# A hand-ordered attention and convolution kernel: its engines' steps put in another order

**Profiler page.** How to read it: one execution, slowest core, us unless ns; L and a number is a source line. 1 busy time by engine, 2 the same in 40 slices (tenths; PEclk the granted TensorE clock), 3 DMA queues, 4 the chain that set the end, 5 groups by cost and what they waited for, 6 DMA issues and landing times.

```text
span 346.6 us, 6558 instructions
## 1 busy us (share of the span) xinstructions
PE 314.0 (91%) x2736; PEld 151.2 (44%) x2736; DVE 265.3 (77%) x506; ACT 166.6 (48%) x290; POOL 23.1 (7%) x30
## 2 busy tenths in 40 slices
PE   7999997999899999999999899999998779887995
PEld 5555632342447436433543345453343354433431
DVE  6879548745499876897997698869877999769654
ACT  1157055645631496358332587075606781364320
POOL 2320100000003100001000200010000001000000
PEclk9999569999999999999999999999999999999999
DMA  8670000000000013000000430000030130013006
GB/s 213 201 195 8 2 0 0 3 0 2 1 2 0 2 34 73 0 2 0 2 3 0 123 74 2 2 0 2 0 94 0 34 71 2 2 35 71 2 0 182
DMA packets 6090, 12.45 MB, mean 36 GB/s; under 512 B 2094, under 2 KB 2734, under 8 KB 5934
## 3 DMA queue, kind: packets, MB, share of 16 engines
q1 hardware_dynamic: 5548, 11.97, 13.2%
q10 hardware_dynamic: 514, 0.08, 0.2%
HBM read 5.32 MB, written 3.15 MB: 24 GB/s over the span
## 4 chain that ended last, share of the span: by engine, by line
PE 62%; DVE 17%; ACT 13%; issue 3%; DMA 3%; SPq 1%; POOL 0%; ACTq 0%; DVEq 0%; POOLq 0%
PE psB L522 9%; ACT pT L2235 5%; DVE cx L1751 5%; PE psR L522 4%; PE psR L901 4%; PE psO L707 4%; PE psA L522 3%; PE psA L698 3%; PE psO L522 3%; PE psS L522 2%; PE psA L676 2%; DMA up<-up 2%; PE psB L1011 2%; PE psA L901 2%; DVE nmp L1611 2%
## 5 line engine op out<-in xcount | busy, mean ns | idle before, releaser
L1762 DVE SCALAR_TENSOR_TENSOR dd<-spp,wt,dd 112x1024 f32<-112x1024 f32 x32 | 41.1, 1283 | 2.6 <-ACT dd L2348 1.9
L1751 DVE SCALAR_TENSOR_TENSOR cx<-cpA,dw2w,cx 128x1024 f32<-128x1024 f32 x32 | 40.9, 1277 | 0.1
L2235 ACT ACTIVATE pT<-psA 128x1024 f32<-128x1024 f32 x24 | 24.6, 1023 | 19.3 <-PE psA L698 16.8
L707 PE MATMUL psO<-pT,vt 128*64 128x512 f32 x96 | 25.0, 610 | 0.4
L1611 DVE TENSOR_REDUCE nmp<-psA 128x2 f32<-128x1024 f32 x16 | 19.6, 1224 | 7.6 <-PE psA L676 7.4
L1751 DVE SCALAR_TENSOR_TENSOR cx<-cpB,dw2w,cx 128x512 f32<-128x512 f32 x32 | 23.7, 742 | 0.1
L901 PE MATMUL psR<-up,wb 128*32 128x256 f32 (+1 forms) x336 | 21.3, 383 | 0.8 <-DMA up<-up 0.8
L1512 DVE BATCH_NORM_STATS2 st<-x 128x6 f32<-128x512 f32 x24 | 16.0, 686 | 0.2
L698 PE MATMUL psA<-qs,ks 50*128 50x512 f32 x48 | 12.3, 508 | 2.4 <-ACT pT L2235 0.9
L901 PEld LDWEIGHTS psR<-up,wb 128*32 128x32 f32 (+1 forms) x336 | 9.7, 109 | 9.4 <-issue 2.8
L2595 POOL TENSOR_TENSOR gr<-gvar,mhalf 128x2 f32<-128x2 f32 x8 | 5.6, 696 | 117.1 <-DVE gvar L1554 117.1
(11 more groups left out here) (466 smaller groups left out, 699.5 us busy)
## 6 DMA issues: line engine op xcount, KB each, us to landing
up<-up SPq DMA_DIRECT2D x12, 200.0 KB, 3.1
out_dram<-x SPq DMA_DIRECT2D x8, 256.0 KB, 2.2
x<-x_dram SPq DMA_DIRECT2D x3, 512.0 KB, 7.5
wt<-params_dram SPq DMA_DIRECT2D x1, 1151.5 KB, 8.7
tp<-tp SPq DMA_DIRECT2D x8, 136.0 KB, 2.4
x<-x_dram SPq DMA_DIRECT2D x8, 128.0 KB, 5.3
out_dram<-x SPq DMA_DIRECT2D x8, 128.0 KB, 2.4
x<-x_dram SPq DMA_DIRECT2D x1, 320.0 KB, 4.6
```

Source lines behind the costliest of these rows:

```text
L707: last = mm(s.o_ps[rows(n), :], s.vt[:, t, :], s.pT[t % 2][:, n * HB:(n + 1) * HB], start=(t == 0), stop=(t == NKT - 1))
L1751: v.scalar_tensor_tensor(acc, img, dw2w[:, blk, tap:tap + 1], acc, ALU.mult, ALU.add).then_inc(cv_s.of(c), 1)
L1762: v.scalar_tensor_tensor(acc, t.spp[:, dy:dy + HH, dx:dx + WW], par("w_spdw")[:, tap:tap + 1], acc, ALU.mult, ALU.add).then_inc(dv_s.of(c), 1)
L2235: a(s.pT[t % 2][:], s.scoreT_ps[:], ACT.Exp).then_inc(ex_s.of(b), 1)
```

**Timings so far.**

- median of 3 runs: 350.88 us
- the runs: 344.01, 350.88, 352.38 us
- span of the profiled execution: 346.6 us
- busy, TensorE / VectorE / ScalarE / GpSimd: 314.0 / 265.3 / 166.6 / 23.1 us
- TensorE's weight loads (beside the matmuls): 151.2 us
- HBM read and written: 5.32 and 3.15 MB

**Task.**

```python
# block 1 (L0): group norm, then
x_attn, x_skip = x[:, :48], x[:, 48:]
xn  = layernorm over the 48 channels of x_attn
q, k, v = batch-normed w_qkv @ xn            # 16, 16 and 48 channels, 1024 pixels
out = v @ softmax(q.T k / 4).T               # 1024 x 1024 scores
y   = batch-normed w_proj @ relu([out, x_skip])
x   = x + y

# block 2 (L1): group norm, then
q, k, v = qkv_w @ x                          # 192 channels each, 8 heads of 24
attn = softmax(l2norm(q) l2norm(k).T * temperature)   # 24 x 24 per head
attened = attn @ v
conv_x  = 3x3 depthwise(1x1(v))
t   = cp_in 1x1(attened)                     # 32 channels
ci1 = 1x1(mean of t);  ci2 = 1x1(7x7 dilated depthwise(3x3 depthwise(t)))
channel_map = cp_out 1x1(t * ci1 * ci2)
x1, x2 = 3x3 depthwise(sp_in 1x1(conv_x))
spatial = sp_out 1x1(gelu(x1) * x2)
out = proj((attened + channel_map) * sigmoid(spatial) + conv_x * sigmoid(mean of channel_map))
x   = x + out
```

**Patch.** The lists of calls of TensorE, VectorE, ScalarE and GpSimd are put in another order. No step is added, removed or altered: each engine issues the same instructions with the same waits and signals. SyncE's list stays as it was, with one load and the final waits moved into functions of their own and a loop of two written out; by that all lines behind it are 6 higher in the kernel after (L1609 becomes L1615). The diff moves some 700 lines; its beginning, for TensorE:

```diff
             warm_up(3)
+            setup_ln()
+            first_means()
             warm_up(4)
             warm_up(5)
             warm_up(6)
-            first_means()
+            center(0)
             keep_warm()
...
             score_rows(0, 0)
+            score_rows(0, 1)
+            setup2()
+            center(1)
+            score_rows(0, 2)
+            score_rows(0, 3)
...
+            score_rows(0, 7)
+            rstd_rows(1)
+            setup2_proj()
+            max_rows(0)
+            q_product(1)
+            k_product(1)
+            fill_values(0)
+            v_product(1)
+            scores_t(0, 0)
```

VectorE's beginning, and its part around image 3's block 2:

```diff
             setup_zeros()
+            setup_slot1()
             first_stats(0)
             first_stats(1)
             setup_ln()
             first_moments()
-            group_matrices()
+            setup_marks()
             first_group()
             channel_stats(0, 0, 0)
+            first_shift()
+            normed1_half()
             channel_stats(0, 0, 1)
             channel_stats(0, 0, 2)
-            first_shift()
-            normed1_half()
+            setup_qkv()
+            group_matrices()
...
             moments(1, 3)
+            pad_t(2)
             group_stats(1, 3)
-            copy_wmc(2)
+            sp_conv(2, 0)
             group_shift(1, 3)
             normed(3)
-            pad_t(2)
-            sp_conv(2, 0)
-            ci1_scale(2)
             sp_conv(2, 1)
             sp_conv(2, 2)
+            ci1_scale(2)
```

More of the change, by code:

```diff
@@ L448, in load_params1, with load_params2, all_stored @@
                 sp.dma_start(wt[:, 0:N1], params[:, 0:N1]).then_inc(s_w1, 16)
+            def load_params2():
+                sp.dma_start(wt[:, N1:N2], params[:, N1:N2]).then_inc(s_w2, 16)
+            def all_stored():
+                for b in range(B):
+                    sp.wait_ge(s_out[b], 16 * 4)
             def load_blocks():
@@ L491, in _ @@
             load_x(1)
-            sp.dma_start(wt[:, N1:N2], params[:, N1:N2]).then_inc(s_w2, 16)
+            load_params2()
             load_blocks()
-            for i in range(2, B):
-                load_x(i)
+            load_x(2)
+            load_x(3)
             load_biases()
@@ L508, in _ @@
             store(3)
-            for b in range(B):
-                sp.wait_ge(s_out[b], 16 * 4)
+            all_stored()
         @block.tensor
@@ L1055, in _ @@
             keep_warm()
-            v_product(0)
-            score_rows(0, 0)
+            setup_bias()
+            group_means(0, 0)
+            q_product(0)
+            k_product(0)
+            group_means(0, 1)
+            v_product(0)
+            keep_warm()
+            keep_warm()
+            keep_warm()
+            keep_warm()
+            keep_warm()
+            score_rows(0, 0)
+            score_rows(0, 1)
[3 more added lines that the diff above has]
+            score_rows(0, 3)
             fill_values(0)
-            keep_warm()
+            pixel_var(1)
+            score_rows(0, 4)
+            score_rows(0, 5)
             fill_values(0)
[L1061 to L1065, removed]
+            score_rows(0, 6)
+            score_rows(0, 7)
[7 more added lines that the diff above has]
+            scores_t(0, 0)
             fill_values(0)
             fill_values(0)
[L1068 to L1079, removed]
             score_rows(1, 0)
-            scores_t(0, 0)
             score_rows(1, 1)
@@ L1222, in _ @@
             proj2_last(0)
-            center(3)
+            rstd_rows(3)
+            group_means(1, 2)
+            t_product(1)
             sp_in_a(1)
-            pixel_var(3)
-            t_product(1)
-            group_means(1, 2)
             sp_in_b(1)
-            rstd_rows(3)
+            q_product(3)
             ci1_product(1)
             conv1_a(2)
-            q_product(3)
             conv1_b(2)
             ci2a(1)
+            k_product(3)
+            transpose_x(2, 0)
             conv1_last(2)
-            transpose_x(2, 0)
-            k_product(3)
+            v_product(3)
             transpose_x(2, 1)
             transpose_x(2, 2)
-            v_product(3)
+            score_rows(3, 0)
             gram_x(2)
-            score_rows(3, 0)
+            score_rows(3, 1)
             ci2b(1, 0)
             ci2b(1, 1)
-            score_rows(3, 1)
             ci2b(1, 2)
@@ L1271, in _ @@
             pv(3, 1)
-            k_scaled(2)
+            attended_last_b(1)
             scores_t(3, 3)
+            divided_attn(2)
             pv(3, 2)
+            scores_t(3, 4)
             pv(3, 3)
-            scores_t(3, 4)
-            attended_last_b(1)
+            t_head(2)
             scores_t(3, 5)
@@ L1836, in _ @@
             split_max(0)
-            setup2_c()
             layer_norm(1)
+            group_shift(0, 0)
             setup2_d()
@@ L1970, in _ @@
             merge(0, 2)
-            group_stats(0, 3)
-            group_shift(0, 3)
             block1_out(2, 0)
             channel_stats(1, 2, 0)
+            pixel_var(3)
+            block1_out(2, 1)
+            channel_stats(1, 2, 1)
+            channel_stats(1, 2, 2)
             result(0, 0)
             result(0, 1)
+            moments(1, 2)
             result(0, 2)
-            channel_stats(1, 2, 1)
-            block1_out(2, 1)
-            channel_stats(1, 2, 2)
-            pixel_var(3)
-            moments(1, 2)
+            conv2(1, 15)
             group_stats(1, 2)
```

505 lines of the change are left out of this document (247 added, 258 removed).

**Estimate beforehand.** TensorE, busy for 314.0 of 346.6 us, was taken as the bound, through idle pieces and clock. Terms -3.2 - 5.4 - 2.3 - 0 - 3.2 = -14.1 give span 332.5, plus 4.2 around it 337 us; range 331 to 348.

**Effect.** New time over old: 0.9906, so faster.

The changed kernel takes 340.45 us (median of eight executions, 339.98 to 345.09), the kernel before 344.22 (342.76 to 352.38): a ratio of 0.9906, 95% interval 0.9883 to 0.993. It is faster by 1%, within the 2% that count as no change. Forecast were 337 us and 4%. Executions of the kernel before differ by TensorE's clock: of 57 whose granted clock was listed, 37 had 0.992 to 1.00 and took 342.6 to 345.1 us, 20 had 0.959 to 0.984 and took 346.3 to 353.4. The ratios here rest on the executions within 1.5% of the fastest of their kernel. Of the changed kernel's eight, none had more than 0.965.

The account below looks back on a forecast made before the run.

Parts of the forecast that it names:

- rival 1: Half clock returns between row_max(0,0) and row_max(1,0), everything else holds: 5.2 us come back, 342 us; chance 0.26.
- sign of being wrong: Wrong if row_max(1,0) comes after 48 us at a full clock, or if the middle takes more than 184 us.
- The base: Whole kernel: profiled span of 346.6 us taken as an execution like the median one, with 4.2 us around it.
- row_max(0,0) to row_max(1,0): Image 0's maxima and what follows: 18.1 us instead of 23.5, -5.4, with setup2 moved forward and TensorE at 2.4 GHz.
- the fast end: From row_max(0,0) to row_max(1,0): TensorE at 2.4 GHz, -5.4 us; with 35 to 48 us at 1.2 GHz only -0.2.
- Start: Program start to row_max(0,0): 24.6 us instead of 27.80, -3.2; bounds -3.5 and -2.4.
- the bound of -2.4: Up to row_max(0,0): gain of only 2.4 us if TensorE's clock rises some 3 us later.
- the walk: New order stepped through stage by stage, with old-trace durations and 0.1 us per handover.
- Attention: Images 0 and 1, row_max(1,0) to conv1_a(0): two TensorE waits of 1.1 us for exps removed, -2.3; bounds 0 and -3.5.
- Middle: conv1_a(0) to conv1_a(3): TensorE's waits 10.2 us against 11.0, counted as 0; bounds -2 and +2.
- End: conv1_a(3) to the end: TensorE's waits up to ci2b(3,0) 6.5 us instead of 9.7, -3.2; bounds 0 and -4.2.
- the prediction's chain: Chain of latencies from conv1_a(3): ci2b(3,0) comes 46.7 us after it instead of 50.9, -4.2.

Follow-up runs that it names:

- second profile of before: The kernel before, unchanged, profiled a second time: 343.38 us, of which the span is 341.2, at a clock of 1.00.
- together: Kernel after without four start fillers, with conv1_a(3) and its norms ahead of image 2's steps, and ten fillers, most in TensorE's waits: 332.93 us, ratio 0.9689.
- 21 fillers: Kernel after with 21 more TensorE fillers: 6 among image 0's scores, 4 around norms(0), 7 ahead of conv1_a(3), 4 ahead of ci2b(3,0): 336.75 us, ratio 0.979.
- conv1_a(3) ahead: Kernel after with image 3's norms and conv1_a(3) put back ahead of image 2's steps such as pad_t(2) and sp_conv(2,0), no instruction added: 337.43 us, ratio 0.9822.
- the execution of 760 us: One of four executions of the kernel after with 21 more TensorE fillers, left out of its ratio: 760 us, TensorE busy for 746.6 us.

**Why the prediction was wrong.**

The time, 340.45, lies within the range given, but the change is a quarter of the one forecast, and the 337 came out too low on a base that was too high. That rival 1's 342 is close to the time is luck: it had one fall of the clock on the base of 346.6 us, and there are four on a base of 341.2. Neither sign of being wrong that the prediction named came about (row_max(1,0) at 47.7 us with the clock low, the middle 177.7). Step by step, with the second profile of before as the base (all in us; the fifth column is what a changed order reached in that stage, with the clock held from row_max(0,0) on and its fillers paid; the last is after against before):

| stage | forecast change | before, full clock | after | new order, clock held | measured change |
|---|---|---|---|---|---|
| to row_max(0,0) | -3.2 | 27.75 | 26.7 | 25.0 (together) | -1.1 |
| to row_max(1,0) | -5.4 | 18.15 | 21.0 | 18.3 (together) | +2.8 |
| to conv1_a(0) | -2.3 | 35.4 | 33.1 | 33.1 | -2.3 |
| to conv1_a(3) | 0 | 179.5 | 177.7 | 177.5 (21 fillers) | -1.8 |
| to the end | -3.2 | 80.4 | 80.2 | 75.9 (21 fillers) | -0.2 |
| sum | -14.1 | 341.2 | 338.7 | | -2.5 |

**The base: the step that failed first.** "The profiled span lies 4.2 us under the median, so I take it as an execution like the median one with 4.2 us around its span, and the sum is made against 346.6." The first profile was one of the executions with 13 us at half clock, about 348.7 us with the 2.2 around it. The prediction saw the half clock, priced it at 6.4 us (5.4 measured) and even read the 344 us execution as one without it. Then it booked the same 5.4 as a gain of the new order. In 37 of 57 executions the old order does not pay it; 25 of these had a clock of 0.992 to 0.995, so at most a short low stretch, and took 343.8 to 345.1 us, the other 12 342.6 to 344.1.

**row_max(0,0) to row_max(1,0).** The rival "the half clock returns" came true: 6.9 us at half clock. At full clock the new order wins nothing in this stage (18.3 us in the run with everything together, 18.15 in the kernel before): what follows the last maximum's start takes 8.8 us instead of 9.8, but the maxima, with setup2's copies and two fillers among them, take 9.6 instead of 8.4. The prediction's reason for taking the fast end, a thin stretch of 6 us instead of 7.5, did not hold: the stretch ahead of the fall was 8.8 us long (26.7 to 35.5).

**Start.** Measured -1.1, outside the bounds of -2.4 to -3.5. TensorE's matmuls got fast some 3.4 us later, as the bound of -2.4 allowed: the fillers' 0.25 us a matmul are there from 11.56 us on instead of 8.18, and center(0) took 1.97 us instead of the 1.07 of the old order (the granted clock is listed as 1.00 all the while). What the walk missed are the four fillers behind it, 2.0 us, which keep pixel_var(0) waiting with its data there. Without them the gain is 2.7, near the forecast.

**Attention.** Right, in the mechanism too: -2.3 both. The two waits of 1.1 us for exps are gone, and TensorE idles for 0.9 us there now where it idled for 3.5.

**Middle.** Forecast 0 with bounds of 2 either way, measured -1.8. The 6.6 us from proj1_last(3) to conv1_a(3), which were to become 7.75, became 8.4: conv1_a(3) waits for the group norm behind pad_t(2) and sp_conv(2,0), as the prediction said. The prediction counted this as 1 us of waiting. It did not ask what a gap of 4.7 us with 0.9 us of work does to the clock.

**End.** The mechanism was right and larger than forecast: with the clock held, conv1_a(3) to ci2b(3,0) takes 46.3 us, where the prediction's chain gave 46.7, its term of -3.2 gave 47.7, and the old order had 50.9. How the gain splits between middle and end hangs on where conv1_a(3) stands: in the run with everything together the two take 174.8 and 48.8 us, here 177.5 and 46.3, nearly the same sum. The kernel after gives 2.6 of these 4.6 back through the fall at 257.5, and 1.7 more, behind ci2b(3,0), through the one at 308.4. By the Trainium skill, "TensorE: Matmul & The Clock Gate", section "HAM oscillation — how this bites in real kernels", the work behind a gap starts at the slow clock; the trace agrees here (0.9 us of work in 4.7, then a mean clock of 0.51). The prediction weighed this rule for the one place where the old trace showed it, and not for the new gaps that its own walk had found.

So much of the gain went to the clock: 4.3 us at the end, won back by fillers; 2.7 at image 0's scores (18.3 us in the run with everything together, clock held by two fillers, instead of 21.0); about 1.4 at norms(0), where conv1_a(0) to conv1_a(3) takes 176.2 us with conv1_a(3) ahead alone and 174.8 with everything, its two fillers behind head_scores(0) among it. Four fillers around norms(0) cost as much as they won. What decides in a single execution whether the old order's clock falls at 35 us was not found: the same program did both.

**What to carry to other kernels.**

Before a stage's time is booked as the gain of a reordering, look at the granted clock of that stretch in more than one execution, and sum against the execution that keeps it. An order that gathers many small waits into one long gap can give back to TensorE's clock behind the gap much of what it saves in waits, so list the gaps that the new order makes and price each with the half clock. Put fillers into waits; where TensorE feeds VectorE step by step, use no more than hold the clock: six among image 0's scores cost as much as they gave back, two cost next to nothing.

**What the runs showed of the hardware.**

A GpSimd operation of 128 x 2 elements took 0.70 us while VectorE had nothing to do, and 1.69 us while VectorE ran a 112x1024 step with two SBUF inputs beside it (sp_conv(2,0), 1.28 us): the rows of the run with conv1_a(3) ahead and of the kernel after show both. By the Trainium skill, "GPSIMD Engine Reference", section "1. Specifications", GpSimd shares its SBUF interfaces with VectorE, and VectorE's instructions with two SBUF inputs are among those that contend with it; the trace agrees. In the kernel after the same operation took 0.70 us beside a VectorE step of 1.28 us with one of its inputs in PSUM (at 23.6 us), and 1.14 and 1.21 us where steps with two SBUF inputs, of 0.75 and 0.70 us and then of 1.28 us, ran beside it (at 102.0 and 165.3). The extra 1.0 us is most of the 1.4 by which conv1_a(3) came late, and the prediction had put no price on it.

A high busy share in the profile did not go with a clock that stays up: it fell after stretches that the profile counts as 91% and 84% busy, one of score matmuls between maxima and one of products of 1 to 512 columns with two short waits.

The granted clock that the profile lists does not show every slow matmul. At the program's start it is 1.00 while a 128x256 matmul takes 0.45 us in the warm-ups and 0.25 in the fillers behind them, and in the execution of 760 us it is 1.00 with TensorE's busy time more than doubled.
